# Multiplying the hidden layer of the last pair's experts by the gates and summing the experts in PSUM, with statistics instructions for that pair's norms and new schedule tables

**Trace summary.** How to read it: one execution, slowest core, us unless ns; L and a number is a source line. 1 busy time by engine, 2 the same in 40 slices (tenths; PEclk the granted TensorE clock), 3 DMA queues, 4 the chain that set the end, 5 groups by cost and what they waited for, 6 DMA issues and landing times.

```text
span 659.3 us, 27475 instructions
## 1 busy us (share of the span) xinstructions
PE 632.8 (96%) x11948; PEld 363.8 (55%) x11948; DVE 529.0 (80%) x1069; ACT 476.6 (72%) x1215; POOL 278.7 (42%) x357
## 2 busy tenths in 40 slices
PE   7799999999999999999999999999999999999985
PEld 6355555546655565455665466555565556555663
DVE  6787877888697977979788887979869797878666
ACT  3888874986679775896658866787668966688543
POOL 2341313516463093623835155530836229131184
PEclk9999999999999999999999999999999999999999
DMA  5000000000000001000100001000010000000001
GB/s 179 2 2 2 2 3 3 3 2 3 18 2 3 2 2 19 2 2 3 19 2 2 2 3 20 2 2 2 3 19 1 3 3 6 15 2 2 3 4 34
DMA packets 9720, 6.79 MB, mean 10 GB/s; under 512 B 8704, under 2 KB 9088, under 8 KB 9472
## 3 DMA queue, kind: packets, MB, share of 16 engines
q1 hardware_dynamic: 9312, 4.77, 3.0%
q10 hardware_dynamic: 288, 0.27, 0.1%
HBM read 2.93 MB, written 2.10 MB: 8 GB/s over the span
## 4 chain that ended last, share of the span: by engine, by line
PE 84%; ACT 6%; DVE 6%; issue 2%; DMA 1%; POOL 0%; SPq 0%; ACTq 0%; DVEq 0%; POOLq 0%
PE s_bank L613 33%; PE s_bank L579 29%; ACT p L915 4%; PE s_bank L712 3%; PE s_bank L804 3%; PE s_bank L793 3%; PE s_bank L830 3%; DVE nmax L1090 3%; PE s_bank L593 3%; PE s_bank L724 1%; PE s_bank L690 1%; PE s_bank L624 1%; DMA e2t<-ids 1%; PE s_bank L642 1%; ACT g L921 1%
## 5 line engine op out<-in xcount | busy, mean ns | idle before, releaser
L915 ACT ACTIVATE p<-s_bank,nmax 128x512 f32<-128x512 f32 x512 | 347.5, 693 | 134.5 <-DVE nmax L1090 129.4
L1090 DVE TENSOR_REDUCE nmax<-s_bank 128x1 f32<-128x512 f32 x512 | 323.2, 681 | 42.0 <-PE s_bank L579 41.3
L579 PE MATMUL s_bank<-kf,g 64*64 64x512 f32 x2048 | 256.5, 591 | 1.6 <-ACT p L915 1.4
L613 PE MATMUL s_bank<-p,woz 64*64 64x256 f32 x4096 | 246.0, 377 | 2.9 <-ACT p L915 2.9
L613 PEld LDWEIGHTS s_bank<-p,woz 64*64 64x64 f32 x4096 | 158.2, 133 | 108.2 <-issue 31.1
L416 POOL TENSOR_TENSOR woz<-cst,rz 128x256 f32<-128x256 f32 x126 | 74.7, 614 | 243.0 <-DVE rz L1096 243.0
L579 PEld LDWEIGHTS s_bank<-kf,g 64*64 64x64 f32 x2048 | 75.6, 133 | 88.0 <-issue 38.3
L915 ACT ACTIVATION_READ_ACCUMULATOR p<-s_bank,nmax 128x1 f32 x512 | 107.0, 209 | 0.0
L1102 DVE STREAM_TRANSPOSE m<-s_bank 128x512 f32<-128x512 f32 x64 | 45.8, 716 | 36.4 <-PE s_bank L613 36.4
L1451 POOL TENSOR_TENSOR st<-st,power 128x8 f32<-128x8 f32 (+3 forms) x25 | 38.6, 1544 | 37.4 <-DVE st L1117 37.4
L425 POOL TENSOR_TENSOR y<-y,gt 128x768 f32<-128x768 f32 x28 | 41.3, 1474 | 2.8 <-DVE y L1361 2.8
(11 more groups left out here) (133 smaller groups left out, 522.5 us busy)
## 6 DMA issues: line engine op xcount, KB each, us to landing
tower_out<-o SPq DMA_DIRECT2D x16, 128.0 KB, 2.8
cst<-consts SPq DMA_DIRECT2D x1, 1102.0 KB, 8.6
e2t<-ids SPq DMA_DIRECT2D x1, 768.0 KB, 6.0
cst<-consts SPq DMA_DIRECT2D x1, 352.0 KB, 6.4
cst<-consts ACTq DMA_DIRECT2D x1, 256.0 KB, 3.7
e2t<-ids SPq DMA_DIRECT2D x1, 192.0 KB, 3.6
cst<-consts SPq DMA_DIRECT2D x1, 128.0 KB, 3.4
e2t<-ids SPq DMA_DIRECT2D x1, 64.0 KB, 2.1
```

The lines of the kernel that those rows point to most:

```text
L579: last = pe.matmul(double[half(q), 512 * r:512 * r + 512], g[half(r), a // 2 % 2, a % 2, first:first + 64], kf[half(r), par, a // 4, :], s ...
L613: last = pe.matmul(bank("PV", i, a)[half(q), 512 * hh:512 * hh + 256], woz[half(r), kept, 2 * mm + hh, :], keys[:, q, :, :], start=(part = ...
L915: nc.scalar.activation(p[:, 8 * kept + c % 8, :], bank("S", i, c - r)[:, 512 * r:512 * r + 512], ACT.Exp, bias=nmax[:, c % 16:c % 16 + 1], ...
L1090: nc.vector.tensor_reduce(nmax[:, c % 16:c % 16 + 1], bank("S", i, c - r)[:, 512 * r:512 * r + 512], AX.X, ALU.max, negate=True).then_inc( ...
```

**Old kernel.**

| what | us |
|---|---|
| median of 3 runs (lowest, highest) | 660.96 (659.64, 661.63) |
| the profiled execution: its time, and its span in the trace | 661.2, 659.3 |
| TensorE (PE) busy | 632.8 (96%) |
| VectorE (DVE) busy | 529.0 (80%) |
| ScalarE (ACT) busy | 476.6 (72%) |
| GpSimd (POOL) busy | 278.7 (42%) |

**Reference program.**

```python
h = h + _L0_attn_ref(_layernorm(h), ...)
h = h + _L0_ffn_ref(_layernorm(h), ...)

def _L0_ffn_ref(features, ...):
    E, D, H, TOP_K = (6, 64, 64, 2)
    rh = jax.nn.relu(features @ router_w1 + router_b1)
    expert_logits = jax.nn.softmax(rh @ router_w2 + router_b2, axis=-1)
    top_w, top_i = jax.lax.top_k(expert_logits, TOP_K)
    routing_weights = jax.nn.softmax(top_w, axis=-1)
    h1 = jax.nn.relu(jnp.einsum('bsd,edh->bseh', features, expert_w1) + expert_b1)
    h2 = jax.nn.relu(jnp.einsum('bseh,ehf->bsef', h1, expert_w2) + expert_b2)
    expert_out = jnp.einsum('bsef,efo->bseo', h2, expert_w3) + expert_b3
    sel = jnp.take_along_axis(expert_out, top_i[:, :, :, None], axis=2)
    combined = jnp.sum(sel * routing_weights[..., None], axis=2)
    return combined
```

**Change tried.** In the two units of the last pair, the gates are brought to the layout of the experts' hidden layer by matmuls (each gate column spread over 64 columns against the identity, "GT"), VectorE multiplies the hidden layer e2t by them, and the output matmuls then accumulate all six experts and the gated bias ("GB", b3rows) in one PSUM bank; VectorE adds the residual once per unit. GpSimd has no sums to do for these units any more. The norms of the two units use bn_stats and bn_aggr and one instruction per tile for (x - mean) * rstd, without ScalarE's squares. The output has a buffer of its own (o_last) and each unit is stored when it is done. The warming matmuls ahead of the last unit's transposes go from 12 to 3, and all schedule tables have new numbers.

```diff
-WARM0, WARM, WARM_T = 9, (1, 10), 12
-V_FIRST, V_FIRST_ACT = 31, 31
+WARM0, WARM, WARM_T = 9, (1, 10), 3
+V_FIRST, V_FIRST_ACT = 26, 25
...
 P0 = {
-    "SQA": 0, "LNA2": 6, "LNA2_POOL": 0, "LNB": 10, "LNB_POOL": 7, "SQB": 10, "LNB2": 13, "LNB2_POOL": 11,
-    "T": 22, "T_ACT": (21, 23)}
+    "SQA": 7, "LNA2": 9, "LNA2_POOL": 4, "LNB": 13, "LNB_POOL": 6, "SQB": 15, "LNB2": 19, "LNB2_POOL": 9,
+    "T": 23, "T_ACT": (23, 23)}
...
 Z = {
-    "FIN": (10,), "LN": 10, "SQ": 17, "LN2": 20, "T": 30, "T_ACT": 28, "R": 32, "R_ACT": 31, "L": 40,
-    "GATE": (40, 43, 53, 53, 53, 60, 66), "GATE_ACT": (48, 55), "E1": (34, 55, 67), "E1_ACT": (33, 55, 65),
-    "E2": (45, 68, 68), "Y": (70, 74, 91, 95), "Y_DVE": (70, 76, 91, 103), "LN_POOL": 10, "LN2_POOL": 23,
-    "Y_POOL": (88, 92, 105, 114), "E2_ACT": (44, 68, 69)}
+    "FIN": (10,), "LN": 10, "SQ": 33, "LN2": 37, "T": 45, "T_ACT": 44, "R": 47, "R_ACT": 47, "L": 56,
+    "GATE": (57, 59, 80, 85, 97, 101, 104), "GATE_ACT": (80, 95), "E1": (53, 71, 78),
+    "E1_ACT": (52, 72, 94), "E2": (70, 79, 85), "Y": (93, 98, 117, 119), "Y_DVE": (102, 105, 114, 118),
+    "LN_POOL": 1, "LN2_POOL": 29, "Y_POOL": (84, 109, 110, 118), "E2_ACT": (67, 97, 100)}
...
 L = ({
-    "FIN": (61, 65), "LN": 65, "SQ": 66, "LN2": 68, "LN2_POOL": 75, "T": 73, "T_ACT": 74, "R": 91,
-    "R_ACT": 91, "L": 94, "GATE": (95, 98, 98, 103, 118, 124, 125), "GATE_ACT": (97, 127),
...
-    "FIN": (88,), "LN": 82, "SQ": 83, "LN2": 91, "LN2_POOL": 97, "T": 95, "T_ACT": 97, "R": 103,
...
+    "FIN": (60, 67), "LN": 68, "LN2": 79, "LN2_POOL": 73, "T": 80, "T_ACT": 97, "R": 89, "R_ACT": 102,
+    "L": 103, "GATE": (105, 105, 108, 108, 110, 111, 114), "GATE_ACT": (110, 112), "E1": (108, 113, 118),
...
+    "FIN": (74,), "LN": 92, "LN2": 95, "LN2_POOL": 80, "T": 88, "T_ACT": 102, "R": 103, "R_ACT": 103,
...
+            def gated_out(u, slot):
+
+                f, many = u.f, len(u.js)
+                for e in range(EP):
+                    if slot == f["GT"][e]:
+                        if e == 0:
+                            pe.wait_ge(u.gated, 1)
+                        free("GT", u.u, e)
+                        for x in range(2):
+                            for n, j in enumerate(u.js):
+                                for r in range(2):
+                                    for c in range(2):
+                                        first, one = 512 * r + C * (many * x + n), 2 * e + x
+                                        last = pe.matmul(bank("GT", u.u, e)[half(c), first:first + C],
+                                                         gt[half(r), 9, 2 * j + c, one:one + 1].to_broadcast([64, C]),
+                                                         k("ident")[half(r), half(r)], start=True, stop=True,
+                                                         skip_group_check=True)
+                        last.then_inc(u.gt_ps, 1)
...
+                for e in range(EP):
+                    if slot == f["Y"][e]:
+                        if e == 0:
+                            free("OUT", u.u)
+                        pe.wait_ge(u.e2_gated, e + 1)
+                        if e == EP - 1:
+                            pe.wait_ge(u.gb_sb, 1)
+                        for x in (2 * e, 2 * e + 1, NE)[:2 + (e == EP - 1)]:
...
+                                        last = pe.matmul(bank("OUT", u.u)[half(q), 512 * c + C * n:512 * c + C * n + C],
+                                                         left, right, start=(x == 0), stop=(x == NE),
+                                                         skip_group_check=True)
+                        if e == EP - 1:
+                            last.then_inc(u.y_ps, 1)
...
+            def moments_of(u):
+                ln, tiles = u.norm, range(u.parts[0], u.parts[-1])
+                for t in tiles:
+                    last = nc.vector.bn_stats(stats[:, t, :], h[:, 1, t, :])
+                last.then_inc(ln.sums, 1)
+                dve.wait_ge(ln.sums, 1)
+                for t in tiles:
+                    last = nc.vector.bn_aggr(moments[:, t, :], stats[:, t, :])
+                last.then_inc(ln.sums, 1)
+                dve.wait_ge(ln.sums, 2)
+                nc.vector.tensor_scalar(ln.st[:, 3, u.tiles], moments[:, u.tiles, 1], LN_EPS, None, ALU.add).then_inc(ln.sums, 1)
+
+            def normed(u):
+                dve.wait_ge(u.norm.steps, 1)
+                for t in range(u.parts[0], u.parts[-1]):
+                    last = nc.vector.tensor_scalar(x2[:, t, :], h[:, 1, t, :], moments[:, t, 0:1],
+                                                   u.norm.st[:, 4, t:t + 1], ALU.subtract, ALU.mult)
+                last.then_inc(u.norm.steps, 1)
...
-            def outputs(u, n, j, src):
-
-                yt, s2, two = y[:, j % 2, :, :, :], ys[:, j % 2, :, 0, :], slice(2 * j, 2 * j + 2)
...
-                nc.vector.tensor_tensor(yt, src, gt[:, 8, two, :].unsqueeze(3).to_broadcast([128, 2, NE, C]),
-                                        ALU.mult).then_inc(u.y_sb, 1)
-                if j % 2:
-                    dve.wait_ge(u.y_sb, n + 1)
-                    nc.vector.tensor_reduce(s2, yt.rearrange("q t e c -> q t c e"), AX.X, ALU.add).then_inc(y_dve, 1)
...
+            def gated_out(u, slot):
+
+                f, many = u.f, len(u.js)
+                for e in range(EP):
+                    if slot == f["GT_DVE"][e]:
+                        dve.wait_ge(u.e2_sb, e + 1)
+                        dve.wait_ge(u.gt_ps, e + 1)
+                        gates = bank("GT", u.u, e)[:, :].rearrange("q (r y) -> q r y", r=2)
+                        if many == 1:
+                            hidden = e2t[:, 2 * e:2 * e + 2, u.cols].rearrange("q x (r p) -> q r x p", r=2)
+                            last = nc.vector.tensor_tensor(hidden, hidden, gates[:, :, 0:2 * C].rearrange(
+                                "q r (x p) -> q r x p", x=2), ALU.mult)
+                        else:
+                            for x in range(2):
+                                hidden = e2t[:, 2 * e + x, u.cols].rearrange("q (j r p) -> q r j p", r=2, p=64)
+                                last = nc.vector.tensor_tensor(hidden, hidden, gates[:, :, C * many * x:C * many * (x + 1)]
+                                                               .rearrange("q r (j p) -> q r j p", p=64), ALU.mult)
+                        last.then_inc(u.e2_gated, 1)
+                if slot == f["Y_DVE"]:
+                    dve.wait_ge(u.y_ps, 1)
+                    sums = bank("OUT", u.u)[:, :].rearrange("q (c y) -> q c y", c=2)[:, :, 0:C * many]
+                    before, after = (x.rearrange("q (j c) d -> q c j d", c=2) for x in (h[:, 1, u.tiles, :], o_last[:, u.tiles, :]))
+                    nc.vector.tensor_tensor(after, sums.rearrange("q c (j d) -> q c j d", d=C), before, ALU.add).then_inc(u.out_sb, 1)
```

More of the change, by code:

```diff
@@ L147, in ffn @@
         for n, j in enumerate(range(parts[0] // 2, parts[-1] // 2)):
-            if slot == f["YB" if i == PAIRS - 1 else "Y"][n]:
+            if i < PAIRS - 1 and slot == f["Y"][n]:
                 order.append(("Y", u, j))
+        if i == PAIRS - 1:
+            for e in range(EP):
+                if slot == f["GT"][e]:
+                    order.append(("GT", u, e))
+            if slot == f["GB"]:
+                order.append(("GB", u))
+            if slot == f["Y"][0]:
+                order.append(("OUT", u))
     order.extend([("H1", 0), ("TOK", 0), ("H1", 1), ("TOK", 1), ("QK",), ("H1", 2), ("T", 0), ("TOK", 2), ("Q", 0, 0)])
@@ L208, in read_at @@
         slot = f[reader][e - parts[0] // 2 if name == "Y" else e]
+    if name == "GT":
+        slot = f["GT_DVE"][e]
+    if name in ("GB", "OUT"):
+        slot = f["GB_ACT" if name == "GB" else "Y_DVE"]
     return SLOTS * min(i + 1, PAIRS - 1) + slot + 1
@@ L268 @@
     y_sb: object
+    gt_ps: object
+    gb_ps: object
+    gb_sb: object
+    e2_gated: object
+    out_sb: object
     @property
@@ L386, in tower @@
             "ln_dve_u", "ln_step_u", "ln_sq_u", "fin_ps", "hatt_sb", "x2t_ps", "xt_sb", "rh_ps", "rh_sb", "l_ps", "gate", "gate_act",
-            "gated", "e1_ps", "e1_sb", "e2_ps", "e2_sb", "y_ps", "y_sb")] for n in range(1 + len(L))]
-        units, pool0, dve0 = [], 0, 0
+            "gated", "e1_ps", "e1_sb", "e2_ps", "e2_sb", "y_ps", "y_sb", "gt_ps", "gb_ps", "gb_sb",
+            "e2_gated", "out_sb")] for n in range(1 + len(L))]
+        units, pool0 = [], 0
         for u, (pair, parts, f) in enumerate(UNITS):
@@ L391, in tower @@
             sums, steps, squared, *own = unit_sems[max(0, u - PAIRS + 2)]
[L392 to L400, removed]
+            one_norm = Norm(xc[2], sq[2], st[2], sums, steps, squared, n=n, own=(1 if pair == PAIRS - 1 else 2), count=3,
+                            tiles=slice(parts[0], parts[-1]))
+            units.append(Unit(u, pair, parts, f, n, pool0, one_norm, *own))
+            if pair < PAIRS - 1:
+                pool0 += 4 * W_SUM
```

(99 more changed lines are left out.)

54 lines of the change are left out of this document (23 added, 31 removed), and 9 rows, old and new, of tables (F, L).

**Effect.** The edit hardly moved the run time (-0.35%).

The changed kernel takes 657.55 us (median of 17 runs, 656.32 to 660.37) and the kernel before, over its 17 runs, 660.08 us. The ratio is 0.9965, with a 95% interval of 0.9955 to 0.9975: faster, by 0.35%. The forecast, 655.4 us, had more than twice that gain.

What follows compares the result with a forecast made beforehand. TensorE, busy 96% of the span, was taken to bound most of the kernel, a serial VectorE chain its end. 660.96 - 4.1 - 2 + 1 = 655.9 us, with half a microsecond from the start 655.4 us; range 651.5 to 659.0.

Steps and rivals of the forecast that it cites:

- the part that was to bring 5.1 us: Last two pairs' units: 4.1 us less from gate to store, 2 us less for norms and warming, 1 us given back.
- the new tables of start and body: Schedule tables ahead of the drain: a few tenths either way, as TensorE has little idle time outside the first 32 us.
- 4.1 us off between the last gate and the store: End of the kernel: a VectorE chain of 7.6 us gives way to 3.5 us of mostly matmuls, products and hand-overs.
- 2 us off for norms and warming: Drain: norms lose sums, centring, squares and a ScalarE trip; nine of twelve warming matmuls go; 2 us gained.
- 1 us back for work of the pair before: Drain: work of the pair before the last, moved later into the drain, was allowed to cost 1 us of the gain.
- the moment of the last gate: Near the end: the old VectorE chain was counted from 649.3 us, after the last gate, to 656.87 us.
- The condition that the forecast set: Drain: 4.1 us fall away if the larger unit's six products hide behind TensorE, and the last unit's gates too.
- The tail: Last unit, tiles 6 and 7: gate matmuls, three products, exposed output matmuls, one addition and hand-overs, 3.5 us together.
- The 7.6 us: Old kernel, last gate to store: two tile pairs in turn multiplied, reduced over the experts and added on VectorE.
- TensorE's work: Matmul work that the change adds and removes on TensorE: said to nearly cancel.
- The strongest way to a slower kernel: Drain: shorter TensorE bursts lower the granted clock throughout, moved work at half pace, about 10 us more, 665 us; slower: 0.07.
- The 0.84: Granted TensorE clock in the old kernel's last slice, cited for the case that the clock falls for the whole drain.

Runs made afterwards that it cites:

- another variant: The changed kernel with 12 of its 23 warming matmuls moved, from the start and the last unit's transposes into two TensorE waits of the drain: 660.55 us, ratio 1.0008.

**Why the prediction was wrong in size and in place.**

The direction was right, and the time lies inside the range of 651.5 to 659.0 us, but the gain was 2.5 us where 5.5 us were forecast, and it came from another part of the kernel. That the direction came out right is luck: the part that was to bring 5.1 us brought none, and one that was put at a few tenths brought it all.

**The main cause of the gain is a schedule table of the attention pairs.** The forecast gave the new tables of start and body a few tenths, because TensorE has little idle time there. With these tables alone, the last two pairs' units left as they were, the kernel took 656.93 us (ratio to the kernel before 0.9957, 0.9943 to 0.9972), no slower than the changed kernel with 657.55 us (0.9965, 0.9955 to 0.9975). And one number of them does most: moving the second step of the units' norm from slot 21 to slot 20, in the kernel before, gave 657.55 us (0.9962, 0.9947 to 0.9978). The step that failed here was taking small idle time for unimportant idle time: TensorE was idle about 1.1 us of each pair's 77.4, and about 0.5 us of that, once in each pair, was one wait that a single slot removed in most pairs.

The mechanism, as the timelines show it: in that slot a VectorE instruction on 128x8 elements started 0.04 to 0.12 us after a GpSimd instruction on 128x512 and ended with it. In all six pairs that have it, it took 1.00 to 1.08 us, where 0.17 us is its median in the kernel. Behind it came the maxima, then the exponentials, and TensorE's products with the values waited for these. One slot earlier it took 0.43 to 0.51 us, and the wait fell from 2.5 to 0.5 us over five pairs. The Trainium skill, "SBUF — State Buffer", section "SBUF: two separate sides", describes such a case: VectorE and GpSimd share one pair of ports, and of a GpSimd instruction and a VectorE instruction that needs the pair (in a 2-port mode, or with two inputs in SBUF while GpSimd's reads SBUF) the one that starts first has it for the whole instruction, while the other waits. The trace agrees for the one order that it shows: GpSimd had started first in all six pairs, by 0.04 to 0.12 us before the change and by 0.56 to 0.64 us after it, and VectorE's instruction ended 0.02 to 0.03 us after GpSimd's each time. Which mode the VectorE instruction ran in, no run shows.

**The rewritten part brought nothing.** The forecast took 4.1 us off between the last gate and the store, 2 us off for norms and warming, and put 1 us back for work of the pair before that moved into the drain. Counted from the last pair's first score matmul, the last stretch went from 110.13 us to 111.07 us. It closes in three terms:

- The last gate step ends 103.12 us after that start, where it was 100.10 us: +3.02 us.
- From the last gate step to the end of the last addition it takes 5.87 us (648.32 to 654.19), where it was 7.59 us (649.28 to 656.87): -1.72 us.
- The last store takes 2.08 us in place of 2.44 us: -0.36 us.

The new arithmetic, norms, warming and drain tables weren't run apart. The changed kernel with the old tables of start and body, meant to price them together, took 672.77 us because GpSimd came late with the weights for the attention products, and prices nothing.

**The gates.** This is the step that cost most: the forecast took the moment of the last gate as given, at 649.3 us. Before, the output matmuls didn't need the gates, and TensorE could do them while VectorE was still at the gates. Now the larger unit (tiles 0 to 5) has its last gate step much earlier, 92.2 us after the first score in place of 100.1, but its gate matmuls, its products and its 168 output matmul instructions all come behind it, and run until 647.64 us with stops of 0.46 and 1.06 us among them. Only then does TensorE turn to the second expert layer of the last unit (tiles 6 and 7), and its gate matmuls start at 648.92 us, when ScalarE has read the first third of that layer (648.79 us). The last unit's last gate step, with its input ready at 645.20 us, waits on VectorE for the larger unit's addition and so for the same 168 instructions (2.48 us), but at 648.32 us it isn't the last thing that the gate matmuls wait for. The freed 2.66 us of VectorE's time are not on this path. That another order of these steps would give the gain back was not tried.

The condition that the forecast set, that the six products of the larger unit hide, nearly held: TensorE waited 0.77 us for the first of them. The 2 us for norms and warming matmuls don't reach the end: the transposes of the last unit's normed tiles do start 81.0 us after the first score (626.20 - 545.20) in place of 91.0 us (640.20 - 549.18), but the gates and the larger unit's outputs come last. Of the work of the pair before, put at 1 us, two additions of 0.94 us each (at 636.37 and 640.42 us) stand in VectorE's part of the chain.

**The tail.** The forecast had 3.5 us for it. Of the 5.87 us, 1.09 us is a stop of TensorE, and the clock was at half in the profiled execution: 43 output instructions took 1.48 us, where 44 took 1.10 us at full clock in another variant. In the variant with nine warming matmuls fewer at the start, with no stop and a full clock there, it was 3.37 us from the first gate matmul to the end of the addition (648.38 to 651.75), and 4.33 us from the gate step, as the second expert layer's matmuls of that unit came only after it. So the matmuls and products were priced about right; what was left out were the stop, the clock and the matmuls still to come. The 7.6 us that they replace were read rightly in sum, but VectorE multiplied four tile pairs in them, in two rows like this one, and not two:

```profile
649.37 1.82 DVE L1373 TENSOR_TENSOR y<-s_bank,gt 128x768 f32<-128x768 f32 x2
```

**TensorE's work.** It was said to cancel nearly. It rose by 2.36 us in the last stretch, but only by 0.88 us (99.57 us against 98.69 us) in the variant whose clock stayed full. Of the other 1.48 us, 1.01 us is in the last unit's 56 output instructions, which kept TensorE busy for 2.44 us at the half clock and for 1.43 us at the full one.

**The other side.** The strongest way to a slower kernel was said to be the clock, falling for the whole drain. It fell, but at 649.5 us, for the last four microseconds of matmuls, and not alike in every run: the four runs of the changed kernel with a mean clock of 0.999 took 656.32 to 657.38 us, the seven with 0.995 or less 657.47 to 660.37 us. Even the four have gained only 2.9 us in the middle (660.08 to 657.19 us), so the half clock isn't what the forecast mainly missed by. The 0.84 that the forecast read from the kernel before was no sign of such a fall: there the clock was full until 656.7 us, 3.5 us after the last matmul.

**The stops.** They weren't in the forecast, though the kernel before has one of 2.04 us in its drain:

```profile
633.89 0.27 PE L830 MATMUL s_bank<-cst,e2t 64*64 64x64 f32 x2 [2.04 <-issue]
```

Counting every recorded instruction of TensorE (matmuls, weight loads and its semaphore instructions) in the order of their starts, from 0, the stops with no releaser of the drain come after numbers 23232, 24000, 24256 and 24512 in the changed kernel and after 23232 in the one before: all leave 192 when divided by 256. With 36 instructions fewer at the start of the kernel (656.52 us) the last was gone and the one at 24256 stayed at its number, 36 instructions further on in the work; with 12 warming matmuls moved but their number kept (660.55 us), both stayed at the same numbers. The profile has one 16 KB transfer of the instruction queue for each 256 of them. The transfer ahead of the last stop ran from 649.95 to 651.49 us, beside the larger unit's stores, and took 1.54 us, the longest of the changed kernel's 95, which took 0.98 us at the median and over 1.3 us in one of ten; whether the stores delayed it was not tried. The Trainium skill, "Runtime: NRT & Kernel Launch", section "Instruction fetch mechanics", has the same blocks, 16 KiB or 256 instructions, which the trace bears out; it calls the cost of crossing one mostly hidden. Here it is hidden from the third attention pair to the seventh, where 256 instructions take 3.5 to 10.6 us, but not in the second, with a stop after number 3264 in every variant, and not in the drain. There the blocks ahead of the changed kernel's stops took 2.3 to 4.5 us, and the stops 0.4 to 1.1 us. How fast a block passes doesn't settle it alone, as blocks of 2.7 us passed without a stop in the kernel before.

**What to carry to other kernels.**

Before crediting a large rewrite, cut both traces at the same piece of work and compare the stretches: here that alone put all of the gain ahead of the rewritten part. A tiny VectorE instruction that takes several times its usual time is worth moving by a slot, even if the engine isn't the bottleneck, when the bottleneck's next input stands behind it. And when work is moved from a vector engine to many small matmuls at the end of a kernel, count the stops at instruction blocks and the clock into its price, and ask which earlier step the matmuls now have to wait for.

**What the runs showed of the hardware that was not expected.**

- An instruction of 128x8 elements on VectorE took 1.05 us instead of 0.17 us when GpSimd had just started on 128x512 elements, and ended together with it.
- TensorE stopped for 0.4 to 2.0 us at some of the counts of instructions that lie 256 apart, where the 256 before had passed in 2.0 to 4.7 us; with 36 instructions taken away at the start the stop came 36 instructions later in the work.
- Moving warming matmuls away from the start went well once (656.52 us; clock full from 4.3 us on, first score at 20.45 us) and badly in another variant that had the same warming at the start (660.55 us; clock at half from 15.3 to 22.2 us, first score at 22.54 us). What decides between the two stays open.
